# A selective scan over states: dt by the Softplus table, one more exchanged state a step, and one GpSimd product for two states

**Profiler page.** The page is one execution under the profiler, slowest core; times in us unless marked ns, Lnnn a source line. Parts: engine busy times, 40 slices in busy tenths (PEclk is TensorE's granted clock), DMA queues, the critical chain, the costliest instruction groups (busy, mean ns, idle before and its releaser), DMA issues.

```text
span 1825.1 us, 22876 instructions; the slowest of 8 cores (1815.3 to 1825.1 us)
## 1 busy us (share of the span) xinstructions
PE 1420.6 (78%) x7034; PEld 1078.3 (59%) x7034; DVE 1726.8 (95%) x1971; ACT 1350.2 (74%) x2513; POOL 1634.5 (90%) x824
## 2 busy tenths in 40 slices
PE   7899988987787788888878877776667677767767
PEld 5687766766565556666556655554445455555556
DVE  1779999999999999999998999999999999999996
ACT  2677888878667888888988776765555677788776
POOL 0388999999999999999999999999999899999995
PEclk9788899998889999998998887786556677777788
DMA  3564555565455555567556555564545555555551
GB/s 97 155 205 167 177 191 178 195 198 196 174 194 202 185 171 189 194 202 192 184 176 211 178 192 198 171 200 166 178 166 177 186 189 166 178 195 183 182 187 51
DMA packets 102253, 327.46 MB, mean 179 GB/s; under 512 B 35798, under 2 KB 53344, under 8 KB 69364
## 3 DMA queue, kind: packets, MB, share of 16 engines
q1 hardware_dynamic: 99124, 321.66, 53.5%
q10 hardware_dynamic: 3008, 4.36, 0.8%
HBM read 302.92 MB, written 23.07 MB: 179 GB/s over the span
## 4 chain that ended last, share of the span: by engine, by line
POOL 32%; issue 27%; DVE 23%; PE 9%; ACT 7%; DMA 2%; DVEq 0%; POOLq 0%; SPq 0%; ACTq 0%
POOL hc L1620 21%; DVE h L1465 16%; DVE u_bank L1458 6%; POOL decay L1607 4%; PE y_bank L646 3%; POOL dt L1592 3%; POOL dtx L1602 2%; ACT decay L1130 2%; PE post_bank L656 2%; ACT gated L1205 1%; ACT u_bank L1150 1%; PE pre_bank L690 1%; DMA h<-in_dw_rep 1%; POOL rstd L1574 1%; DMA bc_rows<-bc_scratch 1%
## 5 line engine op out<-in xcount | busy, mean ns | idle before, releaser
L1620 POOL TENSOR_TENSOR hc<-h,bc_rows 128x1024 f32<-128x1024 f32 x512 | 1202.2, 2363 | 149.2 <-DVE h L1465 120.0
L1465 DVE TENSOR_TENSOR_SCAN h<-decay,carry,u_bank 128x512 f32<-128x512 f32 x726 | 891.6, 1277 | 0.2 <-ACT carry L1144 0.2
L646 PE MATMUL y_bank<-ident,hc 128*128 128x128 f32 x4096 | 659.5, 316 | 277.3 <-POOL hc L1620 241.8
L646 PEld LDWEIGHTS y_bank<-ident,hc 128*128 128x128 f32 x4096 | 552.5, 163 | 450.0 <-POOL hc L1620 346.7
L1130 ACT ACTIVATE decay<-dt,A 128x512 f32<-128x512 f32 x836 | 553.7, 715 | 108.8 <-DVE h L1465 107.4
L1458 DVE TENSOR_TENSOR u_bank<-dtx_bank,bc_rows 128x512 f32<-128x512 f32 x836 | 536.6, 694 | 5.2 <-DMA bc_rows<-bc_scratch 4.2
L1607 POOL TENSOR_TENSOR decay<-dtx,bc_rows 128x1024 f32<-128x1024 f32 x94 | 222.5, 2367 | 10.1 <-DMA bc_rows<-bc_scratch 10.1
L1465 DVE TENSOR_TENSOR_SCAN h<-u_bank,carry,decay 128x512 f32<-128x512 f32 x170 | 208.2, 1272 | 14.8 <-issue 12.8
L1150 ACT ACTIVATE u_bank<-dt,A 128x512 f32<-128x512 f32 x188 | 128.6, 688 | 100.0 <-DVE h L1465 99.6
L656 PE MATMUL post_bank<-x_halo,conv_w 128*128 128x256 f32 x504 | 134.5, 418 | 14.2 <-ACT xi L1044 11.2
L1465 DVE TENSOR_TENSOR_SCAN h<-decay,u_bank 128x512 f32<-128x512 f32 x110 | 127.7, 1203 | 11.8 <-ACT carry L1144 11.8
(11 more groups left out here) (188 smaller groups left out, 1488.0 us busy)
## 6 DMA issues: line engine op xcount, KB each, us to landing
bc_rows<-bc_scratch SPq DMA_DIRECT2D x254, 1024.0 KB, 5.4
xi<-xi_scratch SPq DMA_DIRECT2D x24, 512.0 KB, 7.4
z_in<-z_scratch SPq DMA_DIRECT2D x16, 512.0 KB, 6.1
z_scratch<-z_out SPq DMA_DIRECT2D x29, 256.0 KB, 6.8
xi_scratch<-xi SPq DMA_DIRECT2D x16, 256.0 KB, 6.7
xi_scratch<-xi_out SPq DMA_DIRECT2D x16, 256.0 KB, 6.8
x_in<-in_x SPq DMA_DIRECT2D x15, 256.0 KB, 6.8
out<-result SPq DMA_DIRECT2D x15, 256.0 KB, 2.8
```

What stands on the lines that cost most here:

```text
L646: return mm(out, in_, ident[:, :], is_transpose=True, start=start, stop=True, skip_group_check=True)
L1465: V.tensor_tensor_scan(h[:, n % RING, a, way], rows[0], rows[1], 0.0 if st.fresh else carry[:, n, a:a + 1], ALU.mult, ALU.add).then_inc(do ...
L1620: G.tensor_tensor(hc[:, n % RING, :, :], h[:, n % RING, :, :], bc_rows[:, n % C_RING, 1, :].rearrange("p (a n) -> p a n", a=1).broadcast_t ...
```

**Starting point.**

| what | value |
| --- | --- |
| time before, median of 3 | 1824.24 us (1821.03 to 1825.96) |
| profiled execution: its span | 1825.1 us, slowest core (1815.3 to 1825.1 us) |
| busy VectorE (DVE) | 1726.8 us, 95% |
| busy GpSimd (POOL) | 1634.5 us, 90% |
| busy TensorE (PE) | 1420.6 us, 78% |
| busy ScalarE (ACT) | 1350.2 us, 74% |
| dtx = dt*xi on GpSimd, halves, x62 | 79.1 us, 1276 ns each |
| Abs and Relu of ScalarE, x63 each | 43.3 and 43.0 us, 687 and 682 ns each |
| Exp and Ln over 1,024 columns, x32 each | 33.9 and 33.8 us |
| one table load of ScalarE | 1283 ns |
| GpSimd idle ahead of hc | 149.2 us, of it 120.0 us until VectorE's h |
| VectorE's wait for dt ahead of the first step | 16.6 us |
| VectorE's waits for GpSimd's u of an exchanged state | 5.3 us in 6 waits, longest 1.9 us |

**Task.**

```python
dt, Bmat, Cmat = jnp.split(x_dbl, [DT_RANK, DT_RANK + D_STATE], axis=2)
dt = jnp.einsum('bkrl,kcr->bkcl', dt, dt_proj_w) + dt_proj_b[None, :, :, None]
dt = jax.nn.softplus(dt)
A = -jnp.exp(A_log)
def step(hs, inp):
    x_t, dt_t, B_t, C_t = inp
    dA = jnp.exp(dt_t[..., None] * A[None])
    hs = hs * dA + (dt_t * x_t)[..., None] * B_t[:, :, None, :]
    y_t = jnp.einsum('bkcn,bkn->bkc', hs, C_t)
    return (hs, y_t)
h0 = jnp.zeros((Bb, K, C, D_STATE), xi.dtype)
_, ys = jax.lax.scan(step, h0, (x_l, dt_l, B_l, C_l))
ys = jnp.moveaxis(ys, 0, -1) + Ds[None, :, :, None] * xs
y = ys[:, 0] + ys[:, 1, :, ::-1]
```

**Patch.** dt is made by Softplus: ScalarE copies the first half with its bias out of the PSUM bank, loads the Softplus table once a step, makes both halves, and loads the table of Exp and Ln again. GpSimd's two sums go, its two products dt*xi are one over both halves, and hc of two states is one instruction that waits for the second of them. h has a ring of six. Every step but the first has one exchanged state more. The first loads of B and C are issued by SyncE.

```diff
-EXCHANGED_EARLY = ((2, 15), (8, 4), (11, 8))
-EXCHANGED = ((4, 0), (6, 3), (8, 5), (11, 8))
-EXCHANGED_POST = ((4, 0), (6, 2), (9, 5))
-EXCHANGED_ALONE = ((4, 0), (6, 3), (8, 5), (11, 8))
-EXCHANGED_POST_ALONE = ((7, 3), (10, 7))
+EXCHANGED_EARLY = ((3, 15), (7, 3), (9, 5), (13, 9))
+EXCHANGED = ((5, 1), (7, 3), (9, 5), (11, 7), (13, 9))
+EXCHANGED_POST = ((5, 1), (7, 3), (9, 5), (13, 9))
+EXCHANGED_ALONE = ((5, 1), (7, 3), (9, 5), (11, 7), (13, 9))
+EXCHANGED_POST_ALONE = ((5, 1), (7, 3), (11, 7))
+DTX_SLOT, FIRST_DTX_SLOT = 11, 13
+H_RING = 6
...
-        h = sb("h", [P, RING, HALVES, WIN])
+        h = sb("h", [P, H_RING, HALVES, WIN])
...
-            def dt_linear(s1, a, bank=pre_bank):
-
-                act.wait_ge(s_dtp, 2 * s1 + a + 1)
-                if a == 0:
-
-                    wait(act, s_dt, HALVES * s1)
-                run(dt_exp[:, a, :], bank[:, :], ACT.Abs, bias=dt_b[:, a:a + 1]).then_inc(s_abs, 1)
-                run(dt_lin[:, a, :], bank[:, :], ACT.Relu, bias=dt_b[:, a:a + 1]).then_inc(s_lin, 1)
-
-            def dt_softplus(s1):
-
-
-                act.wait_ge(s_abs, 2 * s1 + 2)
-                run(dt_exp[:, :, :], dt_exp[:, :, :], ACT.Exp, scale=-1.0).then_inc(s_e, 1)
-                act.wait_ge(s_e, s1 + 1)
-                run(dt_exp[:, :, :], dt_exp[:, :, :], ACT.Ln, bias=1.0).then_inc(s_ln, 1)
+            def copy_first_half(s1):
+
+                act.wait_ge(s_dtp, 2 * s1 + 1)
+                run(dt_lin[:, :], pre_bank[:, :], ACT.Identity, bias=dt_b[:, 0:1]).then_inc(s_lin, 1)
+
+            def softplus_halves(s1):
+
+                act.wait_ge(s_lin, s1)
+                run(dt[s1 % 2][:, 0, :], dt_lin[:, :], ACT.Softplus).then_inc(s_dt, 1)
+                act.wait_ge(s_dtp, 2 * s1 + 2)
+                run(dt[s1 % 2][:, 1, :], pre_bank[:, :], ACT.Softplus, bias=dt_b[:, 1:2]).then_inc(s_dt, 1)
...
-                    if st.early is not None:
-                        if n == (9 if st.first else 5):
+                    if n == (9 if st.first else 5) and not st.last:
+                        if st.early is not None:
                             nc.scalar.preload_act_table_set(SILU_SET)
                             silu_hidden(st.early, post_bank)
-                            nc.scalar.preload_act_table_set(LN_EXP_SET)
+                        nc.scalar.preload_act_table_set(SOFTPLUS_SET)
+                        softplus_halves(s + 1)
+                        nc.scalar.preload_act_table_set(LN_EXP_SET)
...
-                    wait(dve, s_hc, count - RING + 1)
-                    if count >= RING:
-                        wait(dve, s_carry, carries_for(count - RING))
+                    if count >= H_RING:
+                        dve.wait_ge(s_hc, (count - H_RING) // 2 + 1)
+                        wait(dve, s_carry, carries_for(count - H_RING))
                     scan(n, 1, s_h1)
...
-            def dt_sum(s1, par, a):
-
-                if a == 0:
-                    pool.wait_ge(s_ln, s1 + 1)
-                    pool.wait_ge(s_lin, 2 * s1 + 2)
-                G.tensor_tensor(dt[par][:, a, :], dt_exp[:, a, :], dt_lin[:, a, :], ALU.add).then_inc(s_dt, 1)
...
+            def dt_times_x(s1, par):
+
+                pool.wait_ge(s_xi_in, xi_in_count(s1))
+                if s1 < DIRECT:
+                    pool.wait_ge(s_xia, 2 * s1 + 2)
+                wait(pool, s_fill, HALVES * s1)
+                wait(pool, s_su, swapped_before(STATES * s1))
+                pool.wait_ge(s_dt, HALVES * (s1 + 1))
+                G.tensor_tensor(dtx[:, :, :], dt[par][:, :, :], xi[par][:, :, :], ALU.mult).then_inc(s_dtx, 1)
...
-                    pool.wait_ge(s_h, count + 1)
-                    if n % 2 == 0:
+                    if n % 2 == 1:
+                        pool.wait_ge(s_h, count + 1)
                         pool.wait_ge(s_bc[n // 2 % C_PAIRS], 16 * (2 * st.s + n // C_RING + 1))
-                    wait(pool, s_y, count - RING + 1)
-                    G.tensor_tensor(hc[:, n % RING, :, :], h[:, n % RING, :, :],
-                                    bc_rows[:, n % C_RING, 1, :].rearrange("p (a n) -> p a n", a=1).broadcast_to((P, HALVES, WIN)),
-                                    ALU.mult).then_inc(s_hc, 1)
+                        wait(pool, s_y, count - RING + 1)
+                        to, of, row = (n - 1) % RING, (count - 1) % H_RING, (n - 1) % C_RING
+                        G.tensor_tensor(hc[:, to:to + 2, :, :], h[:, of:of + 2, :, :],
+                                        bc_rows[:, row:row + 2, 1:2, :].broadcast_to((P, 2, HALVES, WIN)),
+                                        ALU.mult).then_inc(s_hc, 1)
```

More of the change, by code:

```diff
@@ L105 @@
 SILU_SET = "silu_and_others"
+SOFTPLUS_SET = "softplus"
 class Step:
@@ L301, in build @@
         low_rows = sb("low_rows", [LOW, WIN])
-        dt_lin = sb("dt_lin", [P, HALVES, WIN])
-        dt_exp = sb("dt_exp", [P, HALVES, WIN])
+        dt_lin = sb("dt_lin", [P, WIN])
         skip = sb("skip", [P, HALVES, WIN])
@@ L344, in build @@
         z_banks = [y_bank[:, i * BLOCKS // 2:(i + 1) * BLOCKS // 2, :].rearrange("p j n -> p (j n)") for i in range(2)]
-        gate_w, gate_b = dt_lin, dt_exp
+        gate_w, gate_b = xi[0], skip
         x_end = hidden[:, :, :].rearrange("p a n -> p (a n)")
@@ L412, in build @@
         s_dtp = sem("dt_projected")
[L413 to L416, removed]
+        s_lin = sem("dt_first_half_copied")
         s_dt = sem("dt_ready")
@@ L533, in load_window @@
                 wait(sp, s_xi_st, 16 * (b * PRES + 2 * win + 2))
-                wait(sp, s_dtx, HALVES * (s1 - 1))
+                wait(sp, s_dtx, s1 - 1)
                 wait(sp, s_low, s1)
                 if s1 % WINS == 0:
-                    wait(sp, s_lin, HALVES * s1)
+                    wait(sp, s_dt, HALVES * s1)
                     load_directions_weights(k)
@@ L582, in load_bc @@
                 sp.wait_ge(s_bcst, 32 * (s1 + 1))
-                wait(sp, s_hc, s1 * STATES + 2 * m + 2 - C_RING)
+                wait(sp, s_hc, s1 * PAIRS + m + 1 - C_PAIRS)
                 at = 2 * (m % C_PAIRS)
@@ L586, in load_bc @@
                 sp.dma_start(bc_rows[:, at:at + 2, :, :], src).then_inc(s_bc[m % C_PAIRS], 16)
+            sp.wait_ge(s_setup_dve, SETUP_DVE)
+            for m in (0, 1):
+                load_bc(0, m)
             def step(st):
@@ L688, in dt_proj @@
                 else:
-                    pe.wait_ge(s_lin, 2 * s1 + 1)
+                    pe.wait_ge(s_lin, s1)
                 mm(pre_bank[:, :], dt_w[:, a * P:(a + 1) * P], low_rows[0:RANK, :],
@@ L693, in add_y @@
             def add_y(s, n, left, st):
-                pe.wait_ge(s_hc, s * STATES + n + 1)
+                pe.wait_ge(s_hc, s * PAIRS + n // 2 + 1)
                 if n == 0:
@@ L818, in _ @@
             conv_alone(3, z_banks[1])
-            pe.wait_ge(s_lin, 2)
+            pe.wait_ge(s_dt, HALVES)
             xi_alone(2, pre_bank)
@@ L876, in step @@
                         if n == (9 if st.first else 7):
-                            pe.wait_ge(s_lin, 2 * (s + 1) + 2)
+                            pe.wait_ge(s_dt, HALVES * (s + 2))
                             for a in range(HALVES):
@@ L1061, in silu_xi @@
                     wait(act, s_low, q // 2 - 1)
-                    wait(act, s_dtx, HALVES * (q // 2 - 1))
+                    wait(act, s_dtx, q // 2 - 1)
                 silu_in(xi_at(q), bank, 0, s_xia)
@@ L1089, in copy_low @@
                     nc.scalar.dma_start(bc_dram[par, :, c, :], low_rows[rows, :]).then_inc(s_bcst, 16)
[L1091 to L1098, removed]
             def fill_dtx(s1, a):
-                act.wait_ge(s_dtx, HALVES * s1 + a + 1)
+                act.wait_ge(s_dtx, s1 + 1)
                 wait(act, (s_u0, s_u1)[a], plain_before(s1 * STATES))
                 nc.scalar.copy(dtx_bank[a][:, :], dtx[:, a, :]).then_inc(s_fill, 1)
-            def dt_linear(s1, a, bank=pre_bank):
-                act.wait_ge(s_dtp, 2 * s1 + a + 1)
-                if a == 0:
-                    wait(act, s_dt, HALVES * s1)
-                run(dt_exp[:, a, :], bank[:, :], ACT.Abs, bias=dt_b[:, a:a + 1]).then_inc(s_abs, 1)
-                run(dt_lin[:, a, :], bank[:, :], ACT.Relu, bias=dt_b[:, a:a + 1]).then_inc(s_lin, 1)
-            def dt_softplus(s1):
-                act.wait_ge(s_abs, 2 * s1 + 2)
-                run(dt_exp[:, :, :], dt_exp[:, :, :], ACT.Exp, scale=-1.0).then_inc(s_e, 1)
-                act.wait_ge(s_e, s1 + 1)
-                run(dt_exp[:, :, :], dt_exp[:, :, :], ACT.Ln, bias=1.0).then_inc(s_ln, 1)
+            def copy_first_half(s1):
[6 more added lines that the diff above has]
+                run(dt[s1 % 2][:, 1, :], pre_bank[:, :], ACT.Softplus, bias=dt_b[:, 1:2]).then_inc(s_dt, 1)
             def decays(s, n):
@@ L1141, in keep_carry @@
                 end = WIN - 1 if s // WINS % DIRS == 0 else 0
-                at = (n - 3) % RING
+                at = (s * STATES + n - 3) % H_RING
```

(33 more changed lines are left out.)

**Effect.** The edit cost 7.4% of the run time.

| kernel | us, median | ratio to before | 95% interval |
| --- | --- | --- | --- |
| before | 1825.1 (1821.03 to 1828.43) | 1 | |
| changed | 1964.44 (1955.25 to 1990.93) | 1.0743 | 1.071 to 1.0775 |

The change makes the kernel 7.4% slower, where 1787 us were forecast. The profiled execution of the changed kernel took 1955.25 us; its span is 1953.5 us. The ratios of this document leave out disturbed executions and the medians do not, so where a difference of medians and one of ratios stand side by side, the ratios are the better measure.

What follows compares the result with a forecast made beforehand. The prediction took VectorE to bound the kernel through all steps, with GpSimd keeping up. One more exchanged state in 31 steps, at 1.19 us each, gives 1824 - 37 = 1787 us, between 1768 and 1812.

Steps and rivals of the forecast that it cites:

- VectorE bounds the kernel, and each exchanged state more saves it 1.19 us, 37 us in all: VectorE's scans: a plain state costs 3.54 us, an exchanged one 2.35; one more exchanged in 31 steps saves 37 us.
- GpSimd's sum is 61 us less, so it keeps ahead: GpSimd's work: +73 us added products, -79 dt sums, -49 joined products, -6 joined dt*xi; it stays a little ahead of VectorE.
- h's ring of six: Buffers for h between VectorE and GpSimd: six places were to cover the wait for the second state of a pair.
- ScalarE has the room: ScalarE loses about 68 us of Exp and Ln and two thirds of 86 us Abs and Relu; it has room for additions.
- Softplus: On ScalarE: table loads and two Softplus a step are added, and ScalarE was said to have room for them.
- The strongest way to a slower end: u queues behind GpSimd's 4.5 us product, table loads delay decays: one VectorE wait a step 1855 us, two 1923; slower 0.09.
- A few microseconds at the start: At the kernel's start, where VectorE waits for dt: a few microseconds may go, about as much lost at late u.

**Why the prediction was wrong.**

The main cause: the changed kernel is 7.4% slower (1964.44 us) because ScalarE finishes the decay of exchanged states too late (VectorE's waits ahead of their scans grew from 14.7 to 174.8 us), and two parts of the change do that to it, nearly independently. GpSimd's product over two states costs 69 us (with the product for one state alone put back the kernel took 1895.58 us), the new set of exchanged states 40 us (with the old set alone put back it took 1924.33 us), and with both put back it took 1839.38 us, 0.6% above before. By the ratios to the kernel before, the two are 74 and 46 us. Whether the new set costs by its number of states or by their places no run separates.

- *VectorE bounds the kernel, and each exchanged state more saves it 1.19 us, 37 us in all.* The work did go: VectorE's busy time fell by 30.3 us, and states cost it 3.54 and 2.35 us as forecast. But its idle time rose from 98.3 to 257.0 us. The step from busy time to end time failed. A busy share of 100% in a stretch said that nothing made VectorE wait then, not how much room the others had.
- *GpSimd's sum is 61 us less, so it keeps ahead.* Its busy time fell by 45 us, 16 us short of the forecast, the product over two states took 4530 ns as worked out, and before a scan VectorE never waited for it in the changed kernel's list of waits, neither for u nor for a free place in h's ring of six. This held, and was not what mattered. GpSimd now hands on two states at once: the product of state 0, which had been ready about 2.4 us after its scan, is ready only when state 1 is scanned and 4.5 us have passed. TensorE's idle time ahead of its sums rose from 277.3 to 424.1 us.
- *What stands behind the sums was left out.* In all but the first seven steps TensorE's dt projection follows a sum in its order, and ScalarE's copy of dt waits for it: 142.2 us, where ScalarE's wait at the same place had been 56.7. The Trainium skill, TensorE: Matmul & The Clock Gate, Step-by-step: what each phase is for, says that only weight loads are pulled ahead and that matmuls "stay in program order"; the trace agrees, with the projection at 1458.36 us directly behind the sum that had waited 2.91 us. Behind that wait TensorE's granted clock was 0.50, and the median of one instruction of the projection grew from 692 to 1056 ns. With the old exchanged states, the projection put ahead of the sums took the kernel from 1924.33 to 1874.39 us, by the ratios 43 of the 79 us that the product over two states costs there. With the new ones the same edit brought 26 of 74 us by the ratios; of the rest, 33.8 us of VectorE's waits stand ahead of states 11 and 13, and their way was not tried.
- *ScalarE has the room.* This is the step that failed most plainly. By its sum it had: 68% busy. (Of Abs and Relu three quarters went and not two thirds: a copy of 21.3 us is left of 86.3 us.) But the decay of an exchanged state goes where the scan before it reads, so ScalarE can't start on it before VectorE is there, while a plain decay is made two states ahead. Each exchanged state holds ScalarE until VectorE comes, and all that ScalarE has to do up to the next one must fit into VectorE's time between. With states 5 and 7 exchanged that time is 2.35 + 3.54 = 5.9 us, and ScalarE has 10.9 us between them in the last eight steps, so VectorE waited 3.96 us in one of them, even with the product for one state put back. In the 17 steps before those, with states 5 and 7 exchanged too, the scans of state 7 waited only 7.0 us in all, so the harm depends on what ScalarE has to do between, and not on the exchange alone. VectorE's idle time was 71.0 us ahead of state 7 (59.5 of them ahead of its scans), behind the block with Softplus, and 57.4 us ahead of state 13, behind the block with a Silu of the next convolution.
- *Softplus.* Without its table loads (with Relu in its place) the kernel took 1943.9 us, 20.5 us less (27 by the ratios). The loads are part of ScalarE's 10.9 us, and not the main cause. The Trainium skill, ScalarE: Activation LUTs, What ACT_TABLE_LOAD costs, counts about 1380 ns of drain beside 1283 ns for a load, 2.66 us in all; in this trace a load takes 1.28 us and the next activation starts 1.29 us after its start, so a pair costs 2.6 us here, and the measurement decides.
- *The strongest way to a slower end* was put at 1923 us, with two waits of 2.2 us a step, at a chance of 0.09. It named GpSimd's longer product and ScalarE's table loads, but led through GpSimd's u of exchanged states. The direction came out, and the size nearly: VectorE waited 81 times, 2.2 us in the mean, 2.6 times a step. But that is luck, as the way was ScalarE's decays. VectorE waited for GpSimd's u only in test kernels: 33.0 us with the old exchanged states and the dt projection ahead of the sums, and 40.5 us with ScalarE's exchanged decays issued ahead of its plain ones.
- *A few microseconds at the start.* These came: VectorE's wait for dt ahead of the first step fell from 16.6 to 12.1 us.

Two ties at one place hide each other: with the new exchanged states, moving the dt projection alone took ScalarE's wait for it from 142.2 to 14.4 us and took 14.6 us off VectorE's idle time, since ScalarE was then held at state 5. Without the exchanged state there the same edit took off 58.6 us. In time it brought 17 and 50 us by the medians, 26 and 43 us by the ratios, whose intervals overlap.

What stays open: in the first six steps with exchanged states the waits at states 7 and 9 (19.2 and 12.4 us) stand behind ScalarE's blocks of Silu, as those at state 13 do in later steps; moving these blocks or the exchanged states away from each other was not tried, so that they cause the waits is read from the traces alone. Nor was it tried how the product over two states delays states 11 and 13, nor how the 33.0 us of GpSimd's late products would go with the product over two states kept. Of the changed kernel's 7.4%, about 11 us (0.6%) belong to the rest of the change, which was not taken apart.

**What to carry to other kernels.**

Before work is taken off the busiest engine, list for each instruction what it may start on at the earliest: a value that is written into a buffer that the scan before still reads can't be made ahead, and every such value turns a loosely coupled engine into one in step. Compare, between two such points, the sum of one engine's work with the other's (here 10.9 against 5.9 us), not the shares of the whole span. When two results are joined in one instruction, the first comes later, by the time until the second is made and by the longer run; look at everything that stands behind its reader in that engine's order.

When one wait is removed and the time hardly moves, look for a second tie at the same place before dropping the theory: here runs with each part with and without the other showed that both were real.

**What the runs showed of the hardware.**

A tensor_tensor on GpSimd over 128x2048 took 4530 ns beside 2363 ns for 128x1024, so joining two saves about 0.2 us, as an equal fixed part of each would have it. Softplus over 128x512 took 630 ns out of SBUF and 670 ns out of PSUM with a bias, no longer than the Abs and Relu of before (687 and 682 ns). The profile marked VectorE's waits ahead of exchanged scans as "issue", though in 76 of 77 cases over 0.25 us an exchanged decay of ScalarE ended within 0.25 us of the scan's start: "issue" can stand for a semaphore wait that the records didn't tie to its source.
